# One two-block transformer kernel: first batch's opening, the split of the maxima on GpSimd, and the order of the boom block and second router

### Which function is being tuned?

```python
# x: (2, 1024, 128), float32
q, k = rope(x @ Wq) * 4**-0.5, rope(x @ Wk)        # 32 maps of 4 dimensions, 16 heads
probs = softmax(q k^T)                             # one (1024 x 1024) map per pair of batch and map
w = probs[:, :, 0] - lam * probs[:, :, 1]          # two maps make one head
attn = rmsnorm(w @ v) * subln_g * (1 - LAMBDA_INIT) @ Wo
x = layernorm(x + attn)
x = layernorm(x + moe8_top2(rmsnorm(x) * ln_w))    # 8 experts, width 512
# mixer block:
h = x + conv(ln(x)); h = h + pooled(ln(h))         # cumulative sums of q, k, v
h = h + gelu(ln(h) @ Wb.T + bb) @ Wu.T + bu        # the "boom" block
x = layernorm(x + h)
p = softmax(x @ router_w + router_b)               # second router, 16 experts, top 2, capacity 320
x = layernorm(x + shared_mlp(x) + moe16(x, p))
```

### Which lines change?

The first part issues x ahead of the identity, loads the rotary tables from ScalarE's queue, turns and projects the first two chunks before the other two, projects the values into other banks, and waits for the first group's loads in two halves. The second part moves the split of the maxima from VectorE (two instructions) to GpSimd (three), and puts GpSimd's zero fills between the second and the third split. The third part reorders TensorE, ScalarE and VectorE in the boom block and the second router so that batch 0 comes ahead of chunks 2 and 3.

```diff
+        load_x(0)
         sp.dma_start(ident[:], a["ident"]).then_inc(in_id, 16)
-        load_x(0)
...
-        sp.dma_start(cosT[:], a["cos"]).then_inc(in_tab, 16)
-        sp.dma_start(sinT[:], a["sin"]).then_inc(in_tab, 16)
...
# load_group
-                                 .rearrange("k g d t -> k (g d) t")).then_inc(kq_loaded[u], 16)
+                                 .rearrange("k g d t -> k (g d) t")).then_inc(kq_loaded[u] if g else half_loaded[aa // 2], 16)
...
# GpSimd
+        def split_maxima(p):
+            pool.wait_ge(sm_taken, UNITS * (p + 1))
+            if p >= 2:
+                pool.wait_ge(st_ready, ST_AT["shift", p - 2, 0, 0] + 1)
+            t = TM[p % 2]
+            pool.tensor_scalar(t[:, :, :, MAXROW], mx[p % 2][:], -1.0, None, ALU.mult).then_inc(m_hi, 1)
+            pool.wait_ge(m_hi, 3 * p + 1)
+            pool.tensor_tensor(mlow[:], mx[p % 2][:], t[:, :, :, MAXROW], ALU.add).then_inc(m_hi, 1)
+            pool.wait_ge(m_hi, 3 * p + 2)
+            pool.tensor_scalar(t[:, :, :, MAXROW + 1], mlow[:], -1.0, None, ALU.mult).then_inc(m_hi, 1)
+            pool.wait_ge(m_hi, 3 * p + 3)
+            pool.sem_inc(tm_ready, 1)
...
+        for p in range(2):
+            split_maxima(p)
         (the fills of orows and xslots0, moved down to here)
+        for p in range(2, PHASES):
+            split_maxima(p)
...
# TensorE, opening
-        for c in range(NC):            # turn all four chunks, then project all
+        for c in range(2):
+            turn_x(c)
+        pe.wait_ge(w2_ready, 1)
+        pe.wait_ge(xT_copied, 2)
+        for j in range(4):
+            project_qk(j)
+        pe.wait_ge(qk_taken, 2)
+        for c in range(2, NC):
+            turn_x(c)
+        for j in range(4, 2 * NC):
+            project_qk(j)
+        pe.wait_ge(in_wo, 32)
+        pe.wait_ge(qk_taken, 6)
+        for c in range(NC):
+            project_v(c)               # now into banks 0 to 3
+        pe.wait_ge(qk_taken, 2 * NC)
+        pe.wait_ge(v_copied, NC)
...
# TensorE, boom block and second router
-            if c >= 2:
-                boom_up(0, 2 * c - 4)
-                boom_up(0, 2 * c - 3)
+            if c >= 1:
+                boom_up(0, c - 1)
+        boom_up(0, 3)
...
-        for c in range(1, NC):
-            for f in range(4):
-                boom_up(c, f)
-            if c < NC - 1:
-                boom_down(c - 1)
-        route1(0)
-        boom_down(NC - 2)
+        for f in range(4):
+            boom_up(1, f)
+        boom_down(0)
+        boom_down(1)
+        boom_up(2, 0)
+        boom_up(2, 1)
+        turn_result(0)
+        boom_up(2, 2)
+        boom_up(2, 3)
+        logits1(0)
+        for f in range(4):
+            boom_up(3, f)
+        boom_down(2)
         positions(1, 0, E1)
-        boom_down(NC - 1)
-        route1(1)
+        boom_down(3)
+        turn_result(1)
+        logits1(1)
...
# ScalarE, opening
+        act.dma_start(cosT[:], a["cos"]).then_inc(in_tab, 16)
+        act.dma_start(sinT[:], a["sin"]).then_inc(in_tab, 16)
...
+            if j == 3:
+                for c in range(2, NC):
+                    take_xT(c)
+            if j >= 2 * NC - 1:
+                take_v(j - 2 * NC + 1)
...
# ScalarE, boom block
-        for c in range(3):
+        for c in range(2):
             gelu(c)
         for b in range(NB):
             pair = (2 * b, 2 * b + 1)
             for c in pair:
                 deviation(c)
-            if b == 0:
-                gelu(3)
             for c in pair:
                 turned(5, c, c, xt, bank0=4)
+            if b == 0:
+                gelu(2)
             prob(b)
             for c in pair:
                 rows_of(X, c)
+            if b == 0:
+                gelu(3)
...
# VectorE
-            if n % UNITS == UNITS - 1:
-                split_maxima(n // UNITS)
...
-             lambda begin, finish: [(begin, 0), (begin, 1), (finish, 0), (finish, 1), (choose1, 0),
-                                    (begin, 2), (begin, 3), (finish, 2), (finish, 3), (choose1, 1)])
+             lambda begin, finish: [(begin, 0), (finish, 0), (begin, 1), (finish, 1), (choose1, 0),
+                                    (begin, 2), (finish, 2), (begin, 3), (finish, 3), (choose1, 1)])
```

More of the change, by code:

```diff
@@ L191, in program @@
         TM = [sa(f"TM{u}", [P, QH, 4, RH], BF16) for u in range(2)]
+        mlow = sa("mlow", [P, QH, 4])
         PVs = [sa(f"PVs{u}", [P, C]) for u in range(2)]
@@ L305, in program @@
     kq_loaded = [sem(f"kq_loaded{u}") for u in range(GB)]
+    half_loaded = [sem(f"half_loaded{i}") for i in range(2)]
     sm_ready, sm_taken = sem("sm_ready"), sem("sm_taken")
@@ L567, in _, with scatter_pairs @@
         pool.wait_ge(kq_loaded[GB - 1], 128)
+        def split_maxima(p):
[10 more added lines that the diff above has]
+            pool.sem_inc(tm_ready, 1)
+        def scatter_pairs(dst, n, slots):
+            for c in range(NC):
+                pool.wait_ge(xi_ready, n * NC + c + 1)
+                pool.wait_ge(idx_ready, n * NB + c // 2 + 1)
+                for t in range(TPC * c, TPC * (c + 1)):
+                    for k in range(2):
+                        pool.indirect_dma_start(
+                            dst[:, :], bass.IndirectOffsetOnAxis(ap=idx[:, t, k:k + 1].bitcast(U32), axis=0),
+                            XI[:, t, k, :], None, bounds_check=slots - 1, oob_is_err=False).then_inc(scattered, 16)
+        for p in range(2):
+            split_maxima(p)
         flat = orows.rearrange("r d -> (r d)").rearrange("(p c) -> p c", p=P)
@@ L578, in _ @@
                            empty[:, 0:RW].unsqueeze(1).to_broadcast([P, n, RW])).then_inc(y0_scattered[b], 16)
-        def scatter_pairs(dst, n, slots):
-            for c in range(NC):
[L582 to L588, removed]
+        for p in range(2, PHASES):
+            split_maxima(p)
         for b in range(XB):
@@ L652, in _, with turn_x @@
         pe.wait_ge(in_id, 16)
-        for c in range(NC):
+        def turn_x(c):
             pe.wait_ge(in_x[c], 16)
@@ L657, in _, with project_qk @@
             ins.then_inc(xT_ready, 1)
-        pe.wait_ge(w2_ready, 1)
-        pe.wait_ge(xT_copied, NC)
-        for j in range(2 * NC):
+        def project_qk(j):
             c, w = divmod(j, 2)
+            pe.wait_ge(xT_copied, NC if j > 4 else c + 1)
             if j >= 4:
@@ L669, in _, with project_v @@
             ins.then_inc(qk_ready, 1)
-        pe.wait_ge(in_wo, 32)
-        for c in range(NC):
-            pe.wait_ge(qk_taken, 2 * NC)
+        def project_v(c):
             for k in range(TPC):
                 t = TPC * c + k
-                ins = pe.matmul(BK[4 + c][:, P * k:P * (k + 1)], XT[:, P * t:P * (t + 1)], wqkv[:, 2, :],
+                ins = pe.matmul(BK[c][:, P * k:P * (k + 1)], XT[:, P * t:P * (t + 1)], wqkv[:, 2, :],
                                 start=True, stop=True)
             ins.then_inc(v_ready, 1)
+        for c in range(2):
[11 more added lines that the diff above has]
+        pe.wait_ge(qk_taken, 6)
+        for c in range(NC):
+            project_v(c)
+        pe.wait_ge(qk_taken, 2 * NC)
+        pe.wait_ge(v_copied, NC)
         def max_scores(n, h):
@@ L686, in max_scores @@
             if h == 0:
-                if m == 0 and half == 0:
-                    pe.wait_ge(kq_loaded[g % GB], 128 * (g // GB + 1))
+                if m < 2 and half == 0 and g == 0:
+                    pe.wait_ge(half_loaded[aa // 2], 64)
+                if m == 0 and half == 0 and g:
+                    pe.wait_ge(kq_loaded[g % GB], 128 * (g // GB + (1 if g % GB else 0)))
                 if n >= 2:
@@ L753, in _ @@
         pe.wait_ge(const_set, 2)
-        pe.wait_ge(v_copied, NC)
         shifted_queries(0)
@@ L978, in _, with turn_result, logits1 @@
             turn(4, c, c, lambda t: XS[:, t, :], 4 + c)
-            if c >= 2:
-                boom_up(0, 2 * c - 4)
-                boom_up(0, 2 * c - 3)
-        def route1(b):
+            if c >= 1:
+                boom_up(0, c - 1)
+        boom_up(0, 3)
+        def turn_result(b):
             for c in (2 * b, 2 * b + 1):
                 turn(5, c, c, lambda t: X[:, t, :], 4 + c)
+        def logits1(b):
             for c in (2 * b, 2 * b + 1):
@@ L1078, in _, with take_xT, take_v @@
         chain = Chain(act, act_step)
-        for c in range(NC):
+        act.dma_start(cosT[:], a["cos"]).then_inc(in_tab, 16)
+        act.dma_start(sinT[:], a["sin"]).then_inc(in_tab, 16)
+        def take_xT(c):
             act.wait_ge(xT_ready, c + 1)
             act.copy(XT[:, C * c:C * (c + 1)], BK[c]).then_inc(xT_copied, 1)
-        for j in range(2 * NC + 1):
+        def take_v(c):
+            act.wait_ge(v_ready, c + 1)
+            b, kt = c // 2, TPC * (c % 2)
+            act.copy(V[:, kt:kt + TPC, NH * b:NH * (b + 1), 0:2 * HD],
+                     BK[c].rearrange("p (k h d) -> p k h d", k=TPC, h=NH)).then_inc(v_copied, 1)
+        for c in range(2):
```

(9 more changed lines are left out.)

### Where does the old version spend its time?

The page is one execution under the profiler, slowest core; times in us unless marked ns, Lnnn a source line. Parts: engine busy times, 40 slices in busy tenths (PEclk is TensorE's granted clock), DMA queues, the critical chain, the costliest instruction groups (busy, mean ns, idle before and its releaser), DMA issues.

```text
span 1200.4 us, 22734 instructions
## 1 busy us (share of the span) xinstructions
PE 1015.3 (85%) x8200; PEld 434.4 (36%) x8233; DVE 911.6 (76%) x1434; ACT 783.1 (65%) x1563; POOL 205.2 (17%) x207
## 2 busy tenths in 40 slices
PE   6599989999999999999999984559999384868990
PEld 3222222222222222222222224426666262735660
DVE  5899979999999999999999968525565588553334
ACT  2259979999999999999999982224444463431333
POOL 7210000000000000000000000722222240073662
PEclk9679989999999999999999996579999696978995
DMA  3498970000000000000000008511111210012423
GB/s 117 142 231 205 159 100 14 2 14 14 15 1 15 14 15 2 14 14 15 1 15 1 1 1 264 159 33 39 33 36 30 72 38 0 1 40 51 125 77 105
DMA packets 76833, 66.85 MB, mean 56 GB/s; under 512 B 9386, under 2 KB 66111, under 8 KB 76743
## 3 DMA queue, kind: packets, MB, share of 16 engines
q1 hardware_dynamic: 70647, 53.91, 18.6%
q0 software_dynamic: 6096, 11.71, 3.4%
HBM read 34.93 MB, written 33.04 MB: 57 GB/s over the span
## 4 chain that ended last, share of the span: by engine, by line
PE 61%; ACT 11%; DVE 11%; issue 8%; POOL 4%; DMA 3%; SPq 1%; DVEq 0%; POOLq 0%; ACTq 0%
PE PVp L745 20%; PE ST L734 18%; ACT E L1131 9%; PE SM L872 6%; POOL xslots L586 3%; PE SM L1045 3%; PE SM L692 2%; DVE mx L1450 2%; PE ST L1055 2%; PE ST L719 2%; PE PVp L889 1%; DVE U L1691 1%; DVE XS L1531 1%; PE ST L925 1%; PE ST L710 1%
## 5 line engine op out<-in xcount | busy, mean ns | idle before, releaser
L1450 DVE TENSOR_REDUCE mx<-SM 128x1 f32<-128x1024 f32 x512 | 592.2, 1218 | 45.8 <-PE SM L692 45.8
L1131 ACT ACTIVATE E<-ST 128x512 f32<-128x512 f32 x1024 | 552.9, 600 | 57.8 <-PE ST L734 46.0
L692 PE MATMUL SM<-KG,QG 64*128 64x512 bf16 x1024 | 333.0, 393 | 10.7 <-DMA KG<-krows 4.3
L734 PE MATMUL ST<-Q,KG 64*128 64x512 bf16 x1024 | 325.8, 386 | 6.0 <-ACT E L1131 5.2
L745 PE MATMUL PVp<-E,Vw 128*32 128x256 f32 x4096 | 322.8, 393 | 0.4 <-ACT E L1131 0.4
L586 POOL DMA_INDIRECT xslots<-XI,idx x64 | 63.5, 993 | 762.5 <-DVE idx L1603 743.8
L745 PEld LDWEIGHTS PVp<-E,Vw 128*32 128x32 f32 x4096 | 84.6, 108 | 190.8 <-ACT E L1131 173.7
L734 PEld LDWEIGHTS ST<-Q,KG 64*128 64x128 bf16 x1024 | 67.9, 93 | 233.7 <-ACT E L1131 197.4
L692 PEld LDWEIGHTS SM<-KG,QG 64*128 64x128 bf16 x1024 | 65.4, 94 | 43.0 <-DVE mx L1450 37.8
L1687 DVE TENSOR_TENSOR A<-SM,B 128x512 f32<-128x512 f32 x39 | 27.0, 692 | 70.9 <-PE SM L872 70.9
L1237 ACT ACTIVATE A<-A 128x512 f32<-128x512 f32 x39 | 24.6, 631 | 77.4 <-DVE A L1687 77.4
(11 more groups left out here) (311 smaller groups left out, 1056.1 us busy)
## 6 DMA issues: line engine op xcount, KB each, us to landing
xslots<-XS SPq DMA_DIRECT2D x4, 2064.0 KB, 34.6
xslots<-XS SPq DMA_DIRECT2D x1, 3096.0 KB, 13.2
QG<-qrows SPq DMA_DIRECT2D x64, 48.0 KB
KG<-krows SPq DMA_DIRECT2D x64, 48.0 KB
XE<-xslots SPq DMA_DIRECT2D x39, 64.5 KB, 1.8
VF<-xslots SPq DMA_DIRECT2D x16, 129.0 KB
orows<-XS POOLq DMA_DIRECT2D x4, 512.0 KB, 9.1
W1A<-in_W1a SPq DMA_DIRECT2D x8, 256.0 KB, 7.0
```

Source lines behind the costliest of these rows:

```text
L692: ins = pe.matmul(SM[n % 2][:, C * h:C * (h + 1)], QG[g % GB][r, P * qt:P * (qt + 1)], KG[g % GB][r, aa % 2, C * h:C * (h + 1)], start=Tru ...
L734: pe.matmul(bank[:], KG[g % GB][r, aa % 2, P * k:P * (k + 1)], Q2[p % 2][r, :], start=True, stop=True).then_inc(st_ready, 1)
L1131: act.activation(E[s % NE][:, aa, :], ST[n % 3][:], ACT.Exp).then_inc(st_taken, 1)
L1450: dve.reduce_max(mx[p % 2][:, m // 4, aa:aa + 1], SM[n % 2][:], AX).then_inc(sm_taken, 1)
```

### How long did it take before?

| what | value |
|---|---|
| median of 3 runs | 1200.64 us (1200.2 to 1202.72) |
| profiled execution, its own time | 1202.22 us |
| its span | 1200.4 us |
| mean granted clock | 0.912 |
| busy: TensorE, VectorE, ScalarE, GpSimd | 85%, 76%, 65%, 17% |
| `mx<-SM` maxima on VectorE, x512 | 592.2 us |
| `E<-ST` exponentials on ScalarE, x1024 | 552.9 us |
| chain of waits: TensorE, ScalarE, VectorE | 61%, 11%, 11% |

### What was expected?

TensorE was taken to bound the attention phases, with ScalarE and VectorE nearly full. From 1200.6 us, 1 (keys), 5.5 (split) and 1 (second router) were subtracted, giving 1193.1 us; predicted 1193 us, range 1184 to 1200.

### What happened to the run time?

Run time went down by 0.95%.

| | before | changed |
|---|---|---|
| median | 1201.68 us (4 runs, 1200.2 to 1202.79) | 1190.28 us (4 runs, 1188.61 to 1191.68) |
| ratio, 95% interval | | 0.9905 (0.9886 to 0.9925) |
| profiled execution's own time / span | 1202.22 / 1200.4 us | 1191.68 / 1189.9 us |
| VectorE busy, instructions | 911.6 us, 1434 | 899.0 us, 1370 |
| GpSimd busy, instructions | 205.2 us, 207 | 232.9 us, 303 |

The change took 11.4 us off the median and 10.5 us off the profiled span. These lines are from the page of the changed kernel: its chain of waits, then its groups of instructions (line, engine, operation, tiles | busy, mean ns of one | idle before, releaser).

The account below looks back on a forecast made before the run.

Parts of the forecast that it names:

- the opening: Before the first score maxima: projecting after two chunks, tables on another queue, pulls the first batch's chain ahead 4 to 5 us.
- the loads awaited in halves: In the opening: half-group loads add little, since the second unit already needs the other half; no size given.
- the wait for the fourth group's keys: Attention near 170 us: keys land behind zero fills in saturated queues, so little lead passes; 1 us of gain counted.
- TensorE's stop: In attention, before the change: TensorE stops near 165 us for the fourth group's keys, which land at 170.1.
- the split's worth: Attention phases after the stall: removing the 0.32 us slip over about 28 phases gains at most 9 us; 5.5 taken.
- This discount: Attention phases: the split's gain cut from at most 9 us to 5.5 us, as ScalarE and VectorE are nearly full.
- GpSimd's longer split: Attention phases: the split of the maxima takes longer on GpSimd but has over 2 us to spare there.
- the second router: GpSimd's 32 back-to-back scatters: first half perhaps 2 us sooner, second hardly; 1 us of gain taken.

### Why was the prediction right, and where its terms were off?

The main cause of the measured 11.4 us is that the split of the maxima left VectorE. On VectorE the two small instructions held up the next row maximum by about 0.4 us, and with two score banks TensorE could not write the next scores: once a phase a score matmul started 0.32 us behind its partner, in a stretch where TensorE had no slack to speak of (busy 19.58 of a phase's 19.95 us). With the split on GpSimd the pair starts together and the period falls from 19.95 to 19.61 us. The last interval of the kernel before, in which no maxima follow the split, already took 19.60 us. With the split alone moved, in the kernel before, the time fell by 11.2 us, from 1197.33 to 1186.11 us (ratio 0.9907, 0.9879 to 0.9935); 8.7 of them lie inside the attention by two traces. Point by point:

- The prediction was 1193 us, 1184 to 1200, faster. Measured were 1190.28 us.
- It said that the opening would bring the first score maxima ahead by 4 to 5 us. They start at 40.43 instead of 46.10 us, 5.67 us sooner, and the first shifted queries are 4.76 us sooner. The chain was read rightly. That the loads awaited in halves add little was not tested alone: the first pair of score matmuls could start at 40.43, and the second waited for keys until 42.33 us.
- It said that little of this would pass the wait for the fourth group's keys, near 170 us, since fills of zeros ahead of them saturate the queues, and counted 1 us of gain there. That little passes came out; the gain did not: the attention was 5.5 us ahead before that wait and 0.36 us behind after it. The keys landed at 170.8 for 170.1 us. TensorE's stop was read too early as well: it fell idle at about 166.8 us in the kernel before, 3.42 us ahead of 170.18, and not near 165. The queue shows how the lead went: SyncE came to its own fills 19.6 us sooner, and they held its queue for 67.81 instead of 44.79 us. On one chip, where only the place of GpSimd's fills differed, SyncE's fills held the queue for 61.75 us with GpSimd's behind the second split and 41.12 us with them ahead. The Trainium skill states in "DMA: Bandwidth & Descriptors", section "Issuing engines are not separate DMA queues", that transfers started by different engines run on the same 16 DMA engines and interleave. These two traces agree: a fill of 2064 KB took 39.1 us to land beside GpSimd's fills and 31.5 us without.
- It bounded the split's worth by the slip of 0.32 us a phase, 9 us over about 28 phases behind that wait, but took 5.5 us, because ScalarE and VectorE are nearly full too. This discount is the step that was mis-sized: over the 26 intervals behind the wait the attention got 8.3 us shorter (from 0.36 us behind to 7.93 us ahead). Neither engine took the gain back; in a phase of 19.60 us they were busy 18.3 and 18.4 us, and with the slip gone VectorE reduced eight maxima in a row without a gap. The Trainium skill, "Perfetto Trace Analysis", section "Optimization Strategy", reads the same gap repeated on an engine that should be saturated as a possible sign of too few buffers. Here the repeated gap of 0.32 us went away with the number of banks unchanged, because the consumer's extra work left.
- It said that GpSimd's longer split has over 2 us to spare. It takes 1.03 us and was 1.9 us early: near enough, and TensorE did not wait for it.
- It took 1 us for the second router, because the second batch's slots would hardly come sooner. This term was too small: the stretch from ScalarE's table load ahead of the first GELU to the last scatter fell by 2.6 us, from 76.11 to 73.50. The first batch's scatters started 2.9 us sooner in that stretch. The second batch's slots kept GpSimd idle for only 0.86 us, where 0.30 us lie between most scatters. The new order of the boom block and second router alone, in the kernel before, gave 3.1 us (ratio 0.9973, 0.9957 to 0.9988).

The two mis-sized terms, 5.5 for 8.3 and 1 for 2.6 us, err the same way, by 4.4 us; the keys' term errs the other way by 1.4. That these partly cancel is luck. Added up, -0.36 + 8.3 + 2.6 = 10.5 us, which is the difference of the two profiled spans.

What the fills' place is worth at the end stays open. With the fills put back ahead of the splits the changed kernel was 19.2 us under the kernel before on one chip (ratio 0.9840, 0.9811 to 0.9868) and 16.7 on another (0.9861, 0.9837 to 0.9884), where the changed kernel itself was 14.9 under it (0.9876, 0.9846 to 0.9906); the intervals overlap.

### What carries over to other kernels?

Where a consumer with two buffers does one small extra thing per phase and the producer behind it is the bound, look at the producer's slip at that point: here it was what the extra thing cost, nearly in full, though the consumer's mean load was below its limit. An idle engine with a few microseconds of lead was a good home for it. When a stretch comes ahead, look for the next fixed appointment, here a load behind long fills in the same queue, before counting the gain: a lead of 5.5 us was lost in one wait. Moving transfers to "later" can move them onto others, as it did here, so see which loads with a deadline stand behind them.

### What did the runs show of the hardware?

The same opening took different times in different runs of the same instructions. In one later trace of the kernel before, the first eight projection matmuls took 6.18 us:

```profile
14.32 6.18 PE L667 MATMUL SM<-XT,wq 128*128 128x512 f32 x8 [0.77 <-ACT XT L1081]
```

and in the run with only the new order of the boom block and second router, whose opening is the same, 3.67 us:

```profile
13.48 3.67 PE L667 MATMUL SM<-XT,wq 128*128 128x512 f32 x8 [0.77 <-ACT XT L1090]
```

The first maxima then started at 42.64 instead of 46.03 us. The granted-clock column shows 1.00 in both there, so why it differs is not shown. The run with the shorter opening took 1189.2 us, where eight of the ten runs of that kernel took 1193.8 to 1194.9: some 5 us, as much as the opening's whole gain. Transfers differ between traces too: SyncE's fills of 2064 KB took 34.6 us to land in the first trace of the kernel before and 31.0 in the later one, and it waited for the fourth group's keys in the first and not in the other.

A wait for data cost TensorE more than its idle time. In three traces it sat idle 3.42, 4.21 and 9.59 us for the fourth group's keys, and the phase came 6.2, 6.9 and 12.4 us late: about 2.7 us more each time, with the granted clock at 0.50, the lower of its two levels, for the first microseconds behind the wait.
